# Typed passes of a graph network: gathers two batches ahead, and the block's stream loaded in twelve pieces

## What was changed

Three things are changed in `kind_pass`. PE's gather of batch q+2, instead of q+1, stands ahead of the scatter of batch q; since `got` still has two buffers, a gather now waits for ACT to have taken out the batch two before it. The two tiles `st` of a whole block are replaced by twelve tiles, four each for `hot`, `sel` and `kind`, one copy of each: SyncE loads a piece for the next block as soon as its user in this block is done, and each user waits for its own piece. ACT's mask copy no longer waits for the gather; only the copy of the gathered rows does.

```diff
@@ -1029,7 +1029,10 @@
         sb = lambda n, shape, dt=F32: ctx.enter_context(nc.sbuf_tensor(f"{name}_{n}", shape, dt))
         pb = lambda n, shape: ctx.enter_context(nc.psum_tensor(f"{name}_{n}", shape, F32))
         sem = ctx.enter_context(stage_semaphores(nc, name))
-        st = [sb(f"st{h}", [P, ST_CODE // 2], BF16) for h in range(2)]
+        chunks_in = [BATCH * SPREAD] * (BATCHES - 1) + [HOTS - (BATCHES - 1) * BATCH * SPREAD]
+        hot = [sb(f"hot{q}", [P, chunks_in[q] * P // 2], BF16) for q in range(BATCHES)]
+        sel = [sb(f"sel{q}", [P, BATCH * P // 2], BF16) for q in range(BATCHES)]
+        kind = [sb(f"kind{q}", [P, BATCH * TYPES // 2], BF16) for q in range(BATCHES)]
         extra = [sb(f"extra{h}", [P, sums_w + TYPES]) for h in range(2)]
         feats = [sb(f"feats{n}", [P, BATCH, 3, D], BF16) for n in range(2)]
         masks = [sb(f"masks{n}", [P, BATCH, TYPES, D], BF16) for n in range(2)]
@@ -1045,7 +1048,9 @@
         acc_t = pb("acc_t", [P, 4, P])
         res = pb("res", [P, 512])[:, 0:width]
         hist = pb("hist", [P, 512])[:, 0:BLOCKS]
-        st_in = [m.dma_sem(f"{name}_st_in{h}") for h in range(2)]
+        hot_in = [m.dma_sem(f"{name}_hot_in{q}") for q in range(BATCHES)]
+        sel_in = [m.dma_sem(f"{name}_sel_in{q}") for q in range(BATCHES)]
+        kind_in = [m.dma_sem(f"{name}_kind_in{q}") for q in range(BATCHES)]
         extra_in = [m.dma_sem(f"{name}_extra_in{h}") for h in range(2)]
         (gathered, taken, expanded, added, finished, own_made, own_turned, turned_out, multiplied, hist_made, hist_summed,
          step, passed, src_taken, rows_ready, pe_passed, dve_passed, act_passed) = (
@@ -1053,32 +1058,59 @@
                              "multiplied", "hist_made", "hist_summed", "step", "passed", "src_taken", "rows_ready", "pe_passed", "dve_passed", "act_passed"))
         chunks = ((0, sums_w), (sums_w, XW))
 
-        def hots(h):
-            return st[h][:, :].bitcast(F8)
+        def hots(tile):
+            return tile[:, :].bitcast(F8)
 
         with nc.Block() as block:
             @block.sync
             def _(sp):
-                def load(b, h):
-                    sp.dma_start(st[h][:, :], stream[bass.ds(b, 1), :, 0:ST_CODE // 2].squeeze(0)).then_inc(st_in[h], 16)
+                def load_hot(b, q):
+                    at, n = q * BATCH * SPREAD * P // 2, chunks_in[q] * P // 2
+                    sp.dma_start(hot[q][:, :], stream[bass.ds(b, 1), :, at:at + n].squeeze(0)).then_inc(hot_in[q], 16)
+
+                def load_sel(b, q):
+                    at, n = (ST_SEL + q * BATCH * P) // 2, BATCH * P // 2
+                    sp.dma_start(sel[q][:, :], stream[bass.ds(b, 1), :, at:at + n].squeeze(0)).then_inc(sel_in[q], 16)
+
+                def load_kind(b, q):
+                    at, n = (ST_KIND + q * BATCH * TYPES) // 2, BATCH * TYPES // 2
+                    sp.dma_start(kind[q][:, :], stream[bass.ds(b, 1), :, at:at + n].squeeze(0)).then_inc(kind_in[q], 16)
 
                 def load_extra(b, h):
                     sp.dma_start(extra[h][:, :], spilled[bass.ds(b * P, P), :]).then_inc(extra_in[h], 16)
 
-                for h in range(2):
-                    load(h, h)
-                    load_extra(h, h)
+                def next_block(b, b2, h):
+                    for q in range(BATCHES):
+                        sp.wait_ge(gathered, b * BATCHES + q + 1)
+                        sp.sem_inc(passed, 1)
+                        load_hot(b2, q)
+                        sp.wait_ge(expanded, b * BATCHES + q + 3)
+                        sp.sem_inc(passed, 1)
+                        load_kind(b2, q)
+                        sp.wait_ge(added, b * BATCHES + q + 3)
+                        sp.sem_inc(passed, 1)
+                        load_sel(b2, q)
+                        if q == 0 and h is not None:
+                            sp.wait_ge(finished, b + 2)
+                            sp.sem_inc(passed, 1)
+                            load_extra(b + 1, h)
+
+                load_extra(0, 0)
+                for q in range(BATCHES):
+                    load_hot(0, q)
+                    load_kind(0, q)
+                    load_sel(0, q)
                 with nc.Fori(0, BLOCKS - 2, 2, engines=[sp.engine], hint_back_edge=True) as pair:
                     b = nc.s_assert_within(pair, 0, BLOCKS - 4, skip_runtime_bounds_check_because=EVEN)
                     for h in range(2):
-                        sp.wait_ge(added, (b + h) * BATCHES + BATCHES + 2)
-                        sp.sem_inc(passed, 1)
-                        load(b + (h + 2), h)
-                        sp.wait_ge(finished, b + h + 3)
-                        sp.sem_inc(passed, 1)
-                        load_extra(b + (h + 2), h)
-                sp.wait_ge(added, (BLOCKS - 1) * BATCHES + 2)
-                load(0, 0)
+                        next_block(b + h, b + h + 1, 1 - h)
+                next_block(BLOCKS - 2, BLOCKS - 1, 1)
+                last = BLOCKS - 1
+                for q in range(2):
+                    sp.wait_ge(gathered, last * BATCHES + q + 1)
+                    load_hot(0, q)
+                sp.wait_ge(expanded, last * BATCHES + 3)
+                load_kind(0, 0)
 
             @block.gpsimd
             def _(pool):
@@ -1102,29 +1134,32 @@
                 mm = nc.tensor.matmul
 
                 def gather(b, q, h):
-                    now = hots(h)
+                    now = hots(hot[q])
+                    pe.wait_ge(taken, b * BATCHES + q + 1)
                     if q == BATCHES - 1:
                         pe.wait_ge(rows_ready, b + 1)
-                        pe.sem_inc(pe_passed, 1)
+                    pe.wait_ge(hot_in[q], b * 16 + 16)
+                    pe.sem_inc(pe_passed, 1)
                     for n in range(BATCH):
                         j = q * BATCH + n
                         spread = SPREAD if j < GROUPS else 1
                         for k in range(spread):
-                            at = j * SPREAD + k
+                            at = n * SPREAD + k
                             rows = m.own48[:, (5 * j >> 1) + k, :, :] if j < GROUPS else own_rows[:, h, :, :]
                             last = mm(got[q & 1][:, n * 3 * D:(n + 1) * 3 * D], now[:, at * P:(at + 1) * P],
                                       rows, start=k == 0, stop=k == spread - 1)
                     last.then_inc(gathered, 1)
 
                 def scatter(b, q, h):
-                    now = hots(h)
+                    now = hots(sel[q])
                     pe.wait_ge(expanded, b * BATCHES + q + 3)
+                    pe.wait_ge(sel_in[q], b * 16 + 16)
                     if q == 0:
                         pe.wait_ge(finished, b + 1)
                     pe.sem_inc(pe_passed, 1)
                     for n in range(BATCH):
                         j = q * BATCH + n
-                        last = mm(acc[h][:, 0:cols_all], now[:, ST_SEL + j * P:ST_SEL + (j + 1) * P],
+                        last = mm(acc[h][:, 0:cols_all], now[:, n * P:(n + 1) * P],
                                   full[q & 1][:, n, :], start=j == 0, stop=j == NT - 1)
                     last.then_inc(added, 1)
 
@@ -1149,24 +1184,23 @@
 
                 pe.sem_inc(hist_summed, 2)
                 pe.sem_inc(added, 2)
+                pe.sem_inc(taken, 2)
                 mm(hist[:, :], m.zeros[:, 0:P], m.zeros[:, 0:BLOCKS], start=True, stop=False, skip_group_check=True)
-                pe.wait_ge(st_in[0], 16)
                 gather(0, 0, 0)
+                gather(0, 1, 0)
                 with nc.Fori(0, BLOCKS, 2, engines=[pe.engine], hint_back_edge=True) as pair:
                     b = nc.s_assert_within(pair, 0, BLOCKS - 2, skip_runtime_bounds_check_because=EVEN)
                     for h in range(2):
-                        gather(b + h, 1, h)
+                        gather(b + h, 2, h)
                         scatter(b + h, 0, h)
                         turn(b + h)
-                        gather(b + h, 2, h)
+                        gather(b + h, 3, h)
                         scatter(b + h, 1, h)
                         multiply(b + h)
-                        gather(b + h, 3, h)
+                        gather(b + h + 1, 0, 1 - h)
                         scatter(b + h, 2, h)
                         histogram(b + h, h)
-                        pe.wait_ge(st_in[1 - h], b * 8 + 16 + 16 * h)
-                        pe.sem_inc(pe_passed, 1)
-                        gather(b + h + 1, 0, 1 - h)
+                        gather(b + h + 1, 1, 1 - h)
                         scatter(b + h, 3, h)
                 turn(BLOCKS)
                 multiply(BLOCKS)
@@ -1176,11 +1210,12 @@
             @block.scalar
             def _(act):
                 def take(b, q, h):
-                    kinds = hots(h)[:, ST_KIND:ST_KIND + NT * TYPES].rearrange("p (j t) -> p j t", t=TYPES)[:, q * BATCH:(q + 1) * BATCH, :]
```

(8 more changed lines are left out.)

## The program it belongs to

```python
# layer 0
A = edge_emb[edge_type].reshape(-1, 16, 16)
msg = jnp.einsum('emh,eh->em', A, features[edge_src])
m = jax.ops.segment_sum(msg, edge_dst, num_segments=n_nodes)
...
# layer 2, twice
for r in range(8):
    msg = msg + jnp.where((edge_type == r)[:, None], x_src @ W[r], 0.)
...
agg = jax.ops.segment_sum(msg * norm[:, None], dst, num_segments=num_nodes)
return agg + x @ root + bias
```

## Where the time went without the edit

| | before |
|---|---|
| time, median of 3 runs | 17290.06 us (17244.43 to 17301.06) |
| time of the profiled execution | 17199.54 us |
| its span | 17197.8 us |
| busy share of the span: PE, PEld, DVE, ACT, POOL | 65%, 51%, 72%, 41%, 53% |
| DMA, mean over the span | 111 GB/s |

### Profiler output for the unedited kernel

The page is one execution under the profiler, slowest core; times in us unless marked ns, Lnnn a source line. Parts: engine busy times, 40 slices in busy tenths (PEclk is TensorE's granted clock), DMA queues, the critical chain, the costliest instruction groups (busy, mean ns, idle before and its releaser), DMA issues. The chain is left out here.

```text
span 17197.8 us, 446535 instructions
## 1 busy us (share of the span) xinstructions
PE 11197.6 (65%) x154456; PEld 8837.3 (51%) x154457; DVE 12296.7 (72%) x23047; ACT 7005.4 (41%) x15752; POOL 9054.0 (53%) x9079
## 2 busy tenths in 40 slices
PE   1332223333333247768999977776775999999998
PEld 1222222222222135547888855554553888888887
DVE  4555556666555547777888867776776899999998
ACT  1222222222222225544555535554553555555554
POOL 2777777777777768860000028886885111111111
PEclk8555555555555579999999989998998999999998
DMA  7222222222222234442222234444444223233322
GB/s 206 78 75 71 70 82 80 82 81 81 74 74 73 88 113 179 179 155 101 105 110 106 105 111 183 184 185 154 182 183 128 82 85 85 84 85 85 84 85 70
DMA packets 1275840, 1901.82 MB, mean 111 GB/s; under 512 B 808266, under 2 KB 1096604, under 8 KB 1212412
## 3 DMA queue, kind: packets, MB, share of 16 engines
q1 hardware_dynamic: 1150557, 1858.03, 32.3%
q0 software_dynamic: 123008, 41.82, 1.6%
q10 hardware_dynamic: 2078, 0.15, 0.0%
HBM read 1450.03 MB, written 449.46 MB: 110 GB/s over the span
## 5 line engine op out<-in xcount | busy, mean ns | idle before, releaser
L627 POOL DMA_INDIRECT rec<-sort_ring,sort_idx x3712 | 4542.2, 1224 | 1576.5 <-issue 1018.8
L1227 DVE TENSOR_TENSOR e_full<-e_feats,e_masks 128x1280 bf16<-128x1280 bf16 x3537 | 2778.3, 840 | 790.0 <-ACT e_feats L1184 407.1
L1127 PE MATMUL e_acc<-e_full,e_st 128*128 128x384 bf16 (+1 forms) x11760 | 2127.2, 328 | 1078.9 <-DVE e_full L1227 1078.5
L695 PE MATMUL sort_ps_count<-sort_hot,upper_b 128*128 x500 | 255.2, 510 | 2972.4 <-DVE sort_hot L765 2964.1
L1183 ACT CAST e_masks<-e_st 128x1280 bf16<-128x1280 fp8e4 x1179 | 1482.1, 1257 | 1375.1 <-PE e_got L1115 1181.7
L1127 PEld LDWEIGHTS e_acc<-e_full,e_st 128*128 128x128 fp8e4 x11760 | 1068.2, 97 | 1804.7 <-issue 1184.6
L1379 PE MATMUL e_acc<-e_outer,e_sel 128*128 128x272 f32 x7840 | 1897.0, 397 | 5.4 <-DVE e_outer L1474 4.1
L1096 POOL TENSOR_SCALAR e_hi<-iota_b,e_src_hi 128x98 bf16<-128x98 bf16 x1764 | 1740.2, 987 | 60.0 <-POOL e_src_lo L1092 60.0
L727 PE MATMUL sort_ps_rows<-ident_h,sort_code 128*128 128x128 f16 x7840 | 1069.4, 308 | 1025.3 <-DVE sort_code L842 835.9
L765 DVE TENSOR_TENSOR sort_hot<-sort_keys,sort_row 128x640 f32 x250 | 204.4, 825 | 2083.5 <-ACT sort_keys L643 2034.7
L1097 POOL TENSOR_SCALAR e_lo<-iota_b,e_src_lo 128x128 bf16<-128x128 bf16 x1764 | 1651.1, 936 | 0.0
(11 more groups left out here) (450 smaller groups left out, 26199.4 us busy)
## 6 DMA issues: line engine op xcount, KB each, us to landing
e_st<-stream SPq DMA_DIRECT2D x297, 2568.0 KB, 9.0
stream<-sort_made SPq DMA_DIRECT2D x98, 2568.0 KB
e_st<-stream SPq DMA_DIRECT2D x99, 1888.0 KB, 7.3
sheaf_gather<-stream SPq DMA_DIRECT2D x393, 384.0 KB, 3.1
tail<-sort_made SPq DMA_DIRECT2D x98, 660.0 KB
sheaf_by_dst<-tail SPq DMA_DIRECT2D x491, 128.0 KB, 3.0
sheaf_sel<-stream SPq DMA_DIRECT2D x490, 128.0 KB, 2.0
rec<-sort_ring,sort_idx POOLq DMA_INDIRECT x3712
```

The source lines that it names most:

```text
L627: nc.gpsimd.indirect_dma_start(out=rec[q], out_offset=bass.IndirectOffsetOnAxis(ap=idx[:, s, q, c:c + 1], axis=0), in_=ring[:, s, q, c, :] ...
L1127: last = mm(acc[h][:, 0:cols_all], now[:, ST_SEL + j * P:ST_SEL + (j + 1) * P], full[q & 1][:, n, :], start=j == 0, stop=j == NT - 1)
L1227: last = v.tensor_tensor(full[q & 1][:, :, 0:cols].rearrange("p j (t k f) -> p j t k f", t=TYPES, k=3)[:, :, :, k, :], feats[q & 1][:, :, ...
```

## On the chip

Faster: a run takes 2.6% less time than it did.

The changed kernel takes 16804.29 us (median of 4 runs, 16763.22 to 16865.22) against 17267.25 us for the kernel before (4 runs, 17193.66 to 17301.06): a ratio of 0.974, 95% interval 0.9695 to 0.9786.

What follows compares the result with a forecast made beforehand. The prediction took a loop through PE, ACT and DVE to bound typed passes. Opening it gains about 1.6 us a block, 470 us over 98 blocks and three passes, less 30 us for POOL: 16850 us, range 16700 to 17070.

Steps and rivals of the forecast that it cites:

- The loop named in the forecast: In typed passes PE gathers, ACT spreads masks and takes rows, DVE expands, PE scatters; a block takes 14.7 us.
- POOL the next limit: POOL fills 12.6 us of a block; with about 0.2 us of its own waits it allows some 12.8 us.
- a like floor of about 13.1 us: ACT's in-order stop for the block's end and the chain through DVE's finish allow about 13.1 us a block.
- gain of 1.6 us: Each block of the typed passes gains about 1.6 us; over 98 blocks and three passes, 470 us.
- The 30 us taken off: Allowance of 30 us off the gain for further stretching of POOL beside a denser DVE.
- The loads: Pieces should not limit: a 384 KB load landed in 3.1 us; a hot piece is issued some 6.5 us before use.
- The danger named: A single-copy piece lands as late as a whole block's load, 9.0 us; kernel about 18670 us; chance of slower 0.05.
- The block of 19.4 us that was feared: If pieces land in 9.0 us, two batches take some 9.7 us and a block 19.4 us.

Runs made afterwards that it cites:

- e3: Not a run: the last of the kernel's three typed passes; a stretch of it in the changed kernel had blocks of 13.28 us.
- e2: Not a run: the second of the kernel's three typed passes; its block took 14.70 us before and 13.44 us in the changed kernel.

## Review

### Why the prediction was right, and where its sum was off

The forecast was 16850 us, with a range of 16700 to 17070; 16804.29 us was measured, 0.974 of the kernel before (0.9695 to 0.9786).

**The main cause.** In the kernel before, ACT's two copies stood in a loop: a batch was expanded by DVE (2.36 us in the trace), scattered by PE (1.78), then the gather of the batch two later ran (0.92), then ACT spread its masks (1.26) and took its rows (0.55), and then DVE could expand it. One turn of it in the trace of the kernel before, in `e3` (start, length; idle before and its releaser in brackets):

```profile
12700.02 0.91 PE L1115 MATMUL e_got<-own,e_st 128*128 128x48 bf16 x30
...
12701.07 1.26 ACT L1183 CAST e_masks<-e_st 128x1280 bf16<-128x1280 fp8e4 x1 [1.33 <-PE e_got L1115]
...
12702.23 0.55 ACT L1184 CAST e_feats<-e_got 128x480 bf16<-128x480 f32 x1
...
12702.96 2.36 DVE L1227 TENSOR_TENSOR e_full<-e_feats,e_masks 128x1280 bf16<-128x1280 bf16 x3 [0.75 <-ACT e_feats L1184]
...
12705.56 1.78 PE L1127 MATMUL e_acc<-e_full,e_st 128*128 128x384 bf16 x10 [0.67 <-DVE e_full L1227]
...
12707.40 0.92 PE L1115 MATMUL e_got<-own,e_st 128*128 128x48 bf16 x30
```

The steps are 6.87 us for two batches, and from gather to gather 7.38 us pass, with the handovers and a piece of the block's end. Four batches took 14.70 us, though no engine had more than 12.6 us of work. The change opens that loop in two ways at once: ACT's masks no longer wait for the gather, which takes 1.26 us out of the loop, and a gather two ahead stands one scatter earlier in PE's program, so that the same steps span three batches instead of two. ACT's wait for gathers, 228.1 of 860 us before, is gone from the changed kernel's list of waits. With the wait of the mask copy alone moved in the kernel before, and gathers and loads as they were, the kernel took 0.9754 of its time (0.972 to 0.9788): the whole gain. With the change complete except for that wait it took 0.9741 (0.9716 to 0.9766): the whole gain again. So each suffices, and together they give no more. All three kernels have blocks of 13.33 to 13.49 us in `e2`, against 14.70, so they seem to meet one next limit; what that limit is was tested on the full change alone.

**The loop named in the forecast: right, but not separated.** It said that "with gathers two batches ahead, and masks free of the gather, that loop opens". It took the two together. The loop's sum shows why one would do: without the 1.26 us two batches need some 5.6 us and handovers, and spread over three batches the loop needs some 4.6 us for two. Both are below the 6.7 us that two batches take at the next limit.

**The next limit: both floors named, the wrong one called next.** The forecast called POOL the next limit, at some 12.8 us a block, and counted a like floor of about 13.1 us, its working not shown, for ACT's stops at the block's end and DVE's closing work. Its gain of 1.6 us is 14.7 less 13.1, so the sum rests on the second floor and not on POOL. That one held, and somewhat higher: a block took 13.44 us in the second typed pass. When POOL made half its tiles the time stayed at 0.9732 (0.9705 to 0.9759) of before. When ACT's small copy of the block's result was moved behind the next batch's masks, the block fell to 12.98 us and the kernel to 0.9649 (0.9617 to 0.9682) of before, so that stop set the block; then POOL was busy 847 of 860 us and PE waited 50.5 us for its tiles. So POOL's floor was well placed, some 13 us, but is reached only with ACT's stop gone.

**The size.** A gain of 1.6 us was forecast for a block, less 30 us in all: 440 us. Measured between the first and last mask copies of the passes it was 412 us, 1.40 us a block. The mis-sized term is the floor of 13.1 us. In one block of the trace ACT waits 2.3 us for PE's product of the block's end before it makes the next masks, and DVE then stands 1.64 us; moving that one copy gave 0.46 us a block. The 30 us taken off were for POOL's work being stretched further beside a busier DVE. That has no counterpart: the two builds of a histogram tile took 1036 and 903 ns on average before and 989 and 910 after, and POOL did not set the block. So it is luck that the 30 us made good half of the 58 us by which 470 us exceeded 412. The medians moved by 463 us; the interval of the ratio spans 370 to 527 us.

**The loads: right.** A 480 KB piece landed in 3.6 us (3.1 us for 384 KB was the forecast's stand-in). It was issued some 5.4 to 6.1 us before its gather, where 6.5 us was forecast, and in the stretch read no gather waited for one. The danger named, a load as late as the whole block's 9.0 us, is real for gathers two ahead: with whole-block loads kept PE waited 3.1 us in every block for the load, the block took 16.07 us at a granted clock of 0.92, and the kernel 17517.19 us in one run. The block of 19.4 us that was feared supposed such a wait on every piece. The pieces without the other parts gave 17260.87 us in one run, beside 17195.77 us for the kernel before: no gain of their own. They pay for the longer lookahead, and that lookahead was not needed: the moved wait alone ran with the old loads.

### What to carry to other kernels

Write down the loop that passes through the engines, with each step's duration, and ask which step depends on nothing in the loop; moving that step's wait behind it can be worth as much as a deeper pipeline, and needs no new buffers. When a change has two parts that shorten the same loop, run each alone before keeping both. An engine that runs its program in order passes on every wait in it: a 0.17 us copy of a result held up 1.8 us of work that was ready, and moving it behind that work gave 0.46 us a block.

### What was not expected of the hardware

The same stream cost the DMA engines more time in pieces: in 860 us of `e2` 158.35 MB in 16,791 packets kept them busy 48.4% before, and 172.29 MB in 119,517 packets 70.7% after. Per MB that is 34% more (0.707/172.29 against 0.484/158.35). The Trainium skill, "DMA: Bandwidth & Descriptors", section "Why small descriptors are slow (HBM only)", tells of a fixed overhead for every packet; the direction agrees, and the size is this case's own.

A piece of 10 KB (`kind`) took 3.0 us from issue to landing in that stretch, hardly less than 3.7 us for 480 KB. It was issued between the larger ones; a small load by itself was not measured.

POOL's tile builds took between 517 and 1815 ns in one stretch of the changed kernel (10300 to 11160 us), and who started first decided it. All 415 builds over 620 ns had started while a DVE expansion step ran; none of the other 352, at 517 to 598 ns, had. Of these, 160 still ran when a step started, and those steps took 824 to 1030 ns, where the 128 steps that met no build took 809 to 827. The Trainium skill, "SBUF — State Buffer", section "SBUF: two separate sides", says that VectorE with two SBUF inputs and a GpSimd instruction that reads SBUF contend for one pair of ports, which the one that starts first holds for its whole instruction. The trace agrees. On average DVE lost little: 852 ns a step, against 836 with POOL's tiles halved.
